# Weight loads over two queues, slice weights through a block-diagonal matrix, and edge constants loaded in the node stage

## The edit

The loads are split: five weight tiles are issued by ACT and counted by `first_in`; the others stay on SyncE behind x, and x's first piece comes in two halves. The slice weights are laid out over 128 partitions (two heads side by side) and multiplied with `ws_bd`, a 128 x 128 matrix with W_slice's transpose twice on its diagonal, so that there are 12 products of 128 columns where there were 24 of 64. They go into three PSUM tiles, and the score product into a fourth. The widening of b_x and the copy into w_cat are done by ACT; DVE finishes wct and bc behind the first three normalised tiles. In the last piece the residual rows are stored tile by tile. The edge stage's constants have their tiles in the outer scope and are loaded in the node stage, behind the second piece of x; the store of the empty list goes behind the first loads of residual rows.

```diff
--- before.py
+++ after.py
@@ -262,6 +262,13 @@
         emptied = sem("list_emptied")
         scan = ctx.enter_context(ExitStack())
         adj = sb("adj", [P, 2, N], c=scan)
+        payload = sb("payload", [P, 2, SPARE + 2], c=scan)
+        lane1, lane = sb("lane1", [P, P], c=scan), sb("lane", [P, 1], c=scan)
+        spare_no = sb("spare_no", [P, SPARE], c=scan)
+        fold_diag = sb("fold_diag", [P, FOLDS * P], c=scan)
+        consts = [(fold_diag[:], t["fold_diag"]), (we[:], t["We"]), (base[:], t["cand_base"]), (before[:], t["before"]),
+                  (tile_no[:], t["tile_no"]), (slot_no[:], t["slot_no"]), (row_no[:], t["row_no"]), (lane1[:], t["lane1"]), (lane[:], t["lane"]),
+                  (spare_no[:], t["spare_no"]), (payload[:, 0, SPARE + 1:], t["lane_up"]), (payload[:, 1, SPARE + 1:], t["lane_up"])]
         adj_in = [sem(f"adj_in{u}") for u in range(2)]
         consts_in = sem("a_consts_in")
 
@@ -273,10 +280,10 @@
             wr_t = sb("wr_t", [P, 2, C], c=c1)
             br = sb("br", [P, C], c=c1)
             be = sb("be", [P, H], c=c1)
-            wx = sb("wx", [G, H, C], c=c1)
-            ws_t = sb("ws_t", [G, G], c=c1)
-            bx = sb("bx", [G, H], c=c1)
-            bx_wide = sb("bx_wide", [G, H, P], c=c1)
+            wx = sb("wx", [P, H // 2, C], c=c1)
+            ws_bd = sb("ws_bd", [P, 2 * G], c=c1)
+            bx = sb("bx", [P, H // 2], c=c1)
+            bx_wide = sb("bx_wide", [P, H // 2, P], c=c1)
             bs = sb("bs", [P, G], c=c1)
             temp = sb("temp", [P, H], c=c1)
             x_sb = sb("x_sb", [P, NT, TAB], c=c1)
@@ -285,28 +292,32 @@
             row_out = sb("row_out", [P, TQ, ROW], c=c1)
             p_t = [ps(f"p_t{u}", [P, C], c1) for u in range(2)]
             p_h = [ps(f"p_h{u}", [P, ROW + H], c1) for u in range(2)]
-            p_r = [ps(f"p_r{u}", [P, C], c1) for u in range(2)]
+            p_r1 = c1.enter_context(nc.psum_tensor("p_r1", [P, S], F32))
+            p_r, p_z = [ps("p_r0", [P, C], c1), p_r1[:, 0:C]], p_r1
             p_w = ps("p_w", [P, S], c1)
             p_v = ps("p_v", [P, S], c1)
 
-            weights_in = sem("weights_in")
-            x_in = sem("x_in")
-            prep_pe, prep_dve = sem("prep_pe"), sem("prep_dve")
+            first_in, weights_in = sem("first_in"), sem("weights_in")
+            x_half_in, x_in = sem("x_half_in"), sem("x_in")
+            prep_pe, prep_dve, prep_act = sem("prep_pe"), sem("prep_dve"), sem("prep_act")
             xn_done, xt_done, xt_copied = sem("xn_done"), sem("xt_done"), sem("xt_copied")
             h_done, h_copied = sem("h_done"), sem("h_copied")
             r_done, r_added, br_added = sem("r_done"), sem("r_added"), sem("br_added")
             row_stored = [sem(f"row_stored{j}") for j in range(TQ)]
             residual_stored = sem("residual_stored")
             norm = Norm("first", x_sb)
-            loads = [
-                (ident[:], t["ident"]), (ones[:], t["ones"]),
+            loads_first = [
                 (w_nat[:], t["W"].rearrange("(b p) i -> p b i", p=P)),
                 (a_bd[:], t["a_bd"].rearrange("(b p) i -> p b i", p=P)),
+                (ident[:], t["ident"]),
                 (w_cat[:, :, 0:C], t["W_t"].rearrange("(b p) i -> p b i", p=P)),
                 (wr_t[:], t["Wr_t"].rearrange("(b p) i -> p b i", p=P)),
+            ]
+            loads = [
+                (bx[:], t["b_x_t"]), (ws_bd[:], t["W_slice_bd"]),
+                (wx[:], t["W_x"].rearrange("(b p) i -> p b i", p=P)),
                 (br[:], t["br"]), (be[:], t["be"]),
-                (wx[:], t["W_x"].rearrange("(h p) i -> p h i", p=G)),
-                (ws_t[:], t["W_slice_t"]), (bx[:], t["b_x_t"]), (bs[:], t["b_slice"]), (temp[:], t["temp"]),
+                (bs[:], t["b_slice"]), (temp[:], t["temp"]), (ones[:], t["ones"]),
             ]
             with nc.Block() as block:
                 @block.sync
@@ -324,12 +335,16 @@
                         sp.wait_ge(r_added, (q + 1) * TQ)
                         sp.dma_start(rr[:, ds(at, TQ), :], x_sb[:, ds(at, TQ), :]).then_inc(residual_stored, 16)
 
-                    load_piece(0)
+                    HALF = TQ // 2
+                    sp.dma_start(x_sb[:, 0:HALF, 0:C], xr[:, 0:HALF, :]).then_inc(x_half_in, 16)
+                    sp.dma_start(x_sb[:, HALF:TQ, 0:C], xr[:, HALF:TQ, :]).then_inc(x_in, 16)
                     for dst, src in loads:
                         sp.dma_start(dst, src).then_inc(weights_in, 16)
                     load_piece(1)
-
-                    def piece(q, more):
+                    for dst, src in consts:
+                        sp.dma_start(dst, src).then_inc(consts_in, 16)
+
+                    def piece(q, more, last=False):
                         if more:
                             load_piece(q + 2)
                         for j in range(TQ):
@@ -337,7 +352,12 @@
                             rows = rows if isinstance(rows, int) else sp.snap(rows)
                             sp.wait_ge(h_copied, q * TQ + j + 1)
                             sp.dma_start(node_table[ds(rows, P), :], row_out[:, j, :]).then_inc(row_stored[j], 16)
-                        store_piece(q)
+                            if last:
+                                at = q * TQ + j
+                                sp.wait_ge(r_added, at + 1)
+                                sp.dma_start(rr[:, at:at + 1, :], x_sb[:, at:at + 1, :]).then_inc(residual_stored, 16)
+                        if not last:
+                            store_piece(q)
                     if XQ > 2:
                         piece(0, True)
                     if XQ > 3:
@@ -345,31 +365,25 @@
                             piece(q, True)
                     for u in range(2):
                         sp.dma_start(adj[:, u, :], t["adj"][u * P:(u + 1) * P, :]).then_inc(adj_in[u], 16)
-                        piece(XQ - 2 + u, False)
+                        piece(XQ - 2 + u, False, u == 1)
                     for j in range(TQ):
                         sp.wait_ge(row_stored[j], 16 * XQ)
-                    sp.wait_ge(residual_stored, 16 * XQ)
+                    sp.wait_ge(residual_stored, 16 * (XQ - 1 + TQ))
 
                 @block.tensor
                 def _(pe):
-                    pe.wait_ge(weights_in, 16 * len(loads))
+                    pe.wait_ge(first_in, 16 * len(loads_first))
 
                     for c in range(2):
                         for b in range(2):
-                            mm = pe.matmul(p_w[:, c * 2 * H:(c + 1) * 2 * H], w_nat[:, b, c * P:(c + 1) * P],
+                            mm = pe.matmul(p_t[1][:, c * 2 * H:(c + 1) * 2 * H], w_nat[:, b, c * P:(c + 1) * P],
                                            a_bd[:, b, :], start=b == 0, stop=b == 1)
                     mm.then_inc(prep_pe, 1)
 
-                    pe.wait_ge(prep_dve, 1)
-                    for h in range(H):
-                        mm = pe.matmul(p_v[:, h * G:(h + 1) * G], bx_wide[:, h, :], ws_t[:], start=True, stop=True)
-                    mm.then_inc(prep_pe, 1)
-
-                    for c in range(2):
-                        pe.wait_ge(prep_dve, 3 + c)
-                        for h in range(H):
-                            mm = pe.matmul(p_w[:, h * G:(h + 1) * G], wx[:, h, c * P:(c + 1) * P], ws_t[:],
-                                           start=True, stop=True)
+                    pe.wait_ge(prep_act, 1)
+                    for out, by in ((p_v, bx_wide), (p_w, wx[:, :, 0:P]), (p_z, wx[:, :, P:C])):
+                        for b in range(H // 2):
+                            mm = pe.matmul(out[:, b * 2 * G:(b + 1) * 2 * G], by[:, b, :], ws_bd[:], start=True, stop=True)
                         mm.then_inc(prep_pe, 1)
                     def turn(tile, j):
                         pe.wait_ge(xn_done, tile + 1)
@@ -381,6 +395,10 @@
                     def products(tile, j):
                         u = j % 2
                         pe.wait_ge(xt_copied, tile + 1)
+                        if isinstance(tile, int) and tile == 0:
+                            pe.wait_ge(prep_act, 2)
+                        if isinstance(tile, int) and tile == 1:
+                            pe.wait_ge(prep_dve, 2)
                         wait(pe, h_copied, tile - 1)
                         wait(pe, r_added, tile - 1)
                         for b in range(2):
@@ -421,6 +440,12 @@
                             copy_features(q, j)
                             if j == 3 and not last:
                                 norm.root(act, q + 1)
+                    for dst, src in loads_first:
+                        act.dma_start(dst, src).then_inc(first_in, 16)
+                    act.wait_ge(weights_in, 16 * len(loads))
+                    nc.scalar.copy(bx_wide[:], bx[:].unsqueeze(2).broadcast_to([P, H // 2, P])).then_inc(prep_act, 1)
+                    act.wait_ge(prep_pe, 1)
```

(60 more changed lines are left out.)

## The computation

```python
n = x.shape[0]                                   # 8192 rows of 256
h = (x @ W.T).reshape(n, H, D)                   # H = 8, D = 32
s_src = jnp.einsum('nhd,hd->nh', h, a_src)
s_dst = jnp.einsum('nhd,hd->nh', h, a_dst)
attn = s_src[:, None, :] + s_dst[None, :, :]
attn = attn + adj_matrix[:, :, None] * We[:, 0] + be
...
return h_out + x @ Wr.T + br
...
xm = (x @ W_x.T + b_x).reshape(B, N, H, P).transpose(0, 2, 1, 3)
temp = jnp.maximum(temperature, 1e-06)
sw = jax.nn.softmax((xm @ W_slice.T + b_slice) / temp, axis=-1)
...
x = x + _L0_gnn_ref(_layernorm(x, axis=-1), adj, ...)
x = x + _L0_ffn_ref((_layernorm(x, axis=-1))[None], ...)[0]
```

## The kernel as it stood

| | us |
|---|---|
| median of 3 runs | 1965.26 |
| lowest and highest | 1962.48, 1967.92 |
| the profiled execution, its time | 1965.93 |
| its span in the trace | 1964.0 |
| PE busy in the span | 1714.9 (87%) |
| DVE busy in the span | 1595.8 (81%) |
| ACT busy in the span | 1249.6 (64%) |

### One profiled run, no edit

One profiled execution on the slowest core, in us unless ns is written; L12 is line 12 of the kernel. 1 busy time (PEld: TensorE's weight loads), 2 busy tenths in 40 slices (PEclk: granted clock), 3 DMA queues, 4 the chain that ended last, 5 costly groups with the idle time before them and its releaser, 6 DMA issues. The chain is left out here.

```text
span 1964.0 us, 24838 instructions
## 1 busy us (share of the span) xinstructions
PE 1714.9 (87%) x6018; PEld 1046.5 (53%) x6018; DVE 1595.8 (81%) x4486; ACT 1249.6 (64%) x1712; POOL 1191.4 (61%) x1015
## 2 busy tenths in 40 slices
PE   6996899999999999999999999748877978663998
PEld 5883355555555555555555555434333535433777
DVE  4662799999999999999999999868999999525112
ACT  1336888888888888888888888317766666321000
POOL 1332778878887888888877778742254747500710
PEclk9998899999999999999999999869999999866899
DMA  4676888998898888888899888324332411130476
GB/s 117 197 242 227 318 332 340 347 346 344 341 345 333 336 340 340 342 338 344 341 345 349 344 345 342 103 76 147 119 128 77 150 52 60 61 109 1 136 197 182
DMA packets 137019, 468.08 MB, mean 238 GB/s; under 512 B 26168, under 2 KB 87647, under 8 KB 128374
## 3 DMA queue, kind: packets, MB, share of 16 engines
q1 hardware_dynamic: 89426, 361.93, 48.9%
q0 software_dynamic: 38256, 96.42, 15.2%
q10 hardware_dynamic: 9216, 8.39, 1.2%
HBM read 436.53 MB, written 52.04 MB: 249 GB/s over the span
## 5 line engine op out<-in xcount | busy, mean ns | idle before, releaser
L703 POOL DMA_INDIRECT near<-node_table,column x640 | 793.4, 1240 | 217.8 <-issue 198.4
L605 PE MATMUL p_f<-adj,fold_diag 128*128 128x512 f32 x1024 | 488.8, 612 | 20.3 <-DMA payload<-in_lane_up 15.6
L669 ACT ACTIVATE seen<-adj 128x8192 bf16<-128x8192 f32 x64 | 450.0, 7031 | 51.8 <-DMA adj<-in_adj 41.7
L674 ACT ACTIVATE seen<-adj 128x8192 bf16<-128x8192 f32 x64 | 448.9, 7015 | 0.1
L605 PEld LDWEIGHTS p_f<-adj,fold_diag 128*128 128x128 f32 x1024 | 186.8, 193 | 212.1 <-issue 178.5
L618 PE MATMUL p_o<-near,ident 128*128 128x256 f32 x1280 | 296.8, 388 | 0.0
L618 PEld LDWEIGHTS p_o<-near,ident 128*128 128x128 f32 x1280 | 242.4, 193 | 31.4
L605 PE MATMUL p_f<-half,fold_diag 128*128 128x512 f32 x512 | 234.4, 600 | 0.0
L1247 ACT ACTIVATE ex<-logit,top 128x64 f32<-128x64 f32 x536 | 178.6, 336 | 18.9 <-DVE top L1174 18.5
L538 DVE TENSOR_TENSOR near<-near,w 128x1280 f32<-128x1280 f32 x128 | 190.2, 1488 | 0.1
L1413 POOL TENSOR_TENSOR slice_sum<-slice_sum,sw 128x512 f32<-128x512 f32 x66 | 85.2, 1291 | 172.2 <-DVE sw L1184 171.9
(11 more groups left out here) (306 smaller groups left out, 2822.9 us busy)
## 6 DMA issues: line engine op xcount, KB each, us to landing
adj<-in_adj SPq DMA_DIRECT2D x64, 4096.0 KB
slice_weights_t<-sw_t SPq DMA_DIRECT2D x67, 256.0 KB, 2.0
big<-slice_weights_t SPq DMA_DIRECT2D x67, 256.0 KB, 3.0
near<-node_table,column POOLq DMA_INDIRECT x640
node_table<-row_out SPq DMA_DIRECT2D x64, 132.0 KB, 3.4
residual_rows<-x_sb SPq DMA_DIRECT2D x8, 1056.0 KB, 5.4
resid<-residual_rows SPq DMA_DIRECT2D x64, 132.0 KB, 2.9
x_sb<-in_x SPq DMA_DIRECT2D x8, 1024.0 KB, 7.8
```

Of the source, the lines that this page charges most:

```text
L605: mm = pe.matmul(p_f[u][:, at], fold_diag[:, g * P:(g + 1) * P], src, start=j == 0, stop=j == FOLDS - PAIRS - 1)
L669: nc.scalar.activation(seen[:], adj[:, u, :], ACT.Sign, accum_out=count[:, tile:tile + 1]).then_inc(counted, 1)
L674: nc.scalar.activation(seen[:], adj[:, u, :], ACT.Abs, accum_out=total[:, tile:tile + 1]).then_inc(counted, 1)
L703: pool.indirect_dma_start(out=near[:, n * SLOTS + k, :], out_offset=None, in_=node_table, in_offset=bass.IndirectOffsetOnAxis(ap=by, axis= ...
```

## Expected

The stage behind the touched stretches was taken to run at its own rate (PE busy 780.86 of 800 us, DVE 792.84). Gains 9 + 3.5 + 7.4 = 20 us: 1965.3 - 20 = 1945 us, range 1939 to 1951.

## On the chip

Change in run time: -1.2%.

The changed kernel takes 1942.74 us (median of 4 runs, 1938.21 to 1945.48); the kernel before takes 1966.01 us (median of 4, 1962.48 to 1967.92). The ratio is 0.988, with a 95% interval of 0.9858 to 0.9903. That is 23.3 us less, inside the range of 1939 to 1951 us. The profiled execution took 1941.73 us, with a span of 1939.9 us and a mean granted clock of 0.951 of full speed.

A forecast was written before the change was run, and what follows sets the result against it.

The forecast's parts named there:

- the stages behind only shift everything by as much: Behind the three touched stretches: the stage runs at its own rate, so their gains shift everything behind by as much.
- The start: Before the node stage's tiles: PE free near 17.5 us, DVE's loop starting near 22 against 31.0; gain 9 us.
- The two queues: Weight loads at the start: nearly the same bytes issued by two queues, the last in near 11 us, against 13.54 before.
- The constants: Start of the edge stage: its constants are already there, so the first fold need not wait; gain 7.4 us.
- The fear that early constants would hold up the loads of x: Node stage: twelve constants queued ahead of the third piece of x could stall it, by 2 to 3 us at most.
- The end of the node stage: Last residual store, split by tile: its last part lands in 3.4 us, like a node_table store; gain 3.5 us.
- The clock: First fold of the edge stage: still begins after some 5 us of idle PE, so nothing counted for the clock.
- The way to slower that it named: Edge stage: granted clock stays lower for three more tiles, costing 48 us, 28 net, giving 1993 us; slower 0.01.

## Afterwards

### Why the prediction was right in its time and wrong in one of its steps

**The main cause.** The changed kernel is 23.3 us faster by its median (1942.7 against 1966.0 us) because the node stage gets to its tiles 11 us earlier (6.5 us of it by half as many slice products, through the block-diagonal matrix) and the first fold of the edge stage, which had waited for its constants, waits 7.2 us less. The last residual add of the node stage is at 152.1 us and not at 163.3, and the fold starts 0.2 us and not 7.4 us after the edge stage begins. At the first gather, GpSimd's first fetch of node rows, the changed kernel is 17.9 us ahead (182.3 against 200.2 us). The prediction said that the stages behind only shift everything by as much. That is borne out within their scatter and no closer: in this pair of traces the lead at the last exponential of the slice stage, 1500 us on, is 18.1 us, but a second trace of the kernel before has that event 4.2 us later than the first, and over eight traces the way there from the first gather took 1531.5 to 1541.1 us.

**The start: forecast 9 us, measured 11.1.** The prediction said that PE would be free of the weight products near 17.5 us and DVE in its loop near 22, 9 us earlier; the trace has 18.0 and 22.36, and the loop is 8.6 us earlier (30.95 before). With the products over 64 partitions again, 24 in place of 12 and all else as changed, the first residual add came at 29.9 us: the block-diagonal matrix with the loads that belong to it is worth 6.5 of the 11.6 us at that add (35.00 to 23.42; 11.1 us are left of them at the last one), and 5.6 us at the first gather. The remaining 5 us are the rest of what was changed at the start: no answer by DVE between the products, the first three tiles normalised ahead of the wait for them, and the new order of the loads. That part is the difference of two measurements, and its parts are not shown one by one. The missing 2 us were overlap that the sum left out: while DVE still finishes wct and bc, PE and ACT already take the first tile through, so that from DVE's loop to its first residual add there is 1.1 us (22.36 to 23.42) where there were 4.1 (30.95 to 35.00). Up to 0.9 us of those 4.1 were slower products: the first four of p_h, in the kernel before and then in the changed kernel, took 1.96 and 1.08 us, and from the second tile on both kernels have 1.08. The profile gives a granted clock of 1.00 for both, so what slowed them is open.

```profile
32.14 1.96 PE L387 MATMUL p_h<-w_cat,xn_t 128*128 128x272 f32 x4
```

```profile
19.47 1.08 PE L405 MATMUL p_h<-w_cat,xn_t 128*128 128x272 f32 x4
```

The Trainium skill, "TensorE: Matmul & The Clock Gate", section "LDWEIGHTS (loading the stationary operand)", says that a weight load costs by its columns and not by how many partitions are filled. The traces agree: 16 loads over 64 partitions took 3.49 us in the kernel before, 0.22 us each, and 8 over 128 partitions took 1.83 us in the changed kernel, 0.23 us each. The passes of the products, which hold these loads, took 3.67/16 = 0.23 and 1.91/8 = 0.24 us, the second with twice the columns of output, so that half as many products took half the time.

**The two queues: nothing.** The prediction had the weights, issued over two queues, come in near 11 us; they came at 12.1, and at 13.5 before. With all weights issued by SyncE they came at 11.9, and the first residual add stood at 23.3 us, so the second queue is not what brought them in earlier. With the slice weights over 64 partitions again, and two queues, they came at 13.1: most of the 1.5 us goes with the layout over 128 partitions, by one trace each. The Trainium skill, "DMA: Bandwidth & Descriptors", section "Issuing engines are not separate DMA queues", says that issuing from several engines saves only the time that the issue takes. Here not even that showed.

**The constants: forecast 7.4 us, measured 7.2.** With the twelve loads put back at the start of the edge stage, the first fold again waited 7.6 us, and the first gather was 8.0 us later. The fear that early constants would hold up the loads of x, by 2 to 3 us, did not come true: with them taken out of it the node stage ended at 162.0 us, no earlier than the changed kernel's 161.3.

**The end of the node stage: forecast 3.5 us, measured -0.9.** This is the step that failed. The prediction took the time from the last residual store to the end of the stage for the landing of that one large store, and gave the last part of a split store the 3.4 us that a node-table store takes to land by the median. But the tail behind the last add grew from 8.2 to 9.1 us. In the last 38 us of the node stage the transfers, not the store's size, set the pace. The windows view, of the kernel before and then of the changed kernel, from the issue of the first adjacency tile to the last landing (the last two columns are the DMA engines' busy share and GB/s):

```profile
132.50:170.50 38.00, 30.69 (x150) 25.05 (x148) 17.17 (x64) 10.82 (x30) 9.47 (x13) 0.95 0.99 363
```

```profile
121.50:160.30 38.80, 30.56 (x149) 24.93 (x147) 17.05 (x64) 10.69 (x30) 9.45 (x13) 0.94 0.97 356
```

Busy 0.99 and 0.97 of the time, at the same rate, the DMA engines move two adjacency tiles of 4 MB and then the stores behind them; they need 38.0 and 38.8 us for it. The stage's end is thus set by when the first adjacency load is issued: from there it took 38.9 and 39.0 us in two traces of the kernel before, 39.0 us with the store split alone, and 38.5 to 40.3 us in the changed kernel and the three made from it that keep the load where it was, so that the 0.9 us are within their scatter. With the store split alone the kernel took 1969.9 us against 1967.3, a ratio of 1.0011 (0.9998 to 1.0024), and its stage ended the same 8.2 us after the last add. With the second adjacency tile issued behind the stores, the stage ended 2.7 us after the last add in place of 9.1, and the first gather came 5.6 us earlier; from the first adjacency load to the end it was 33.4 us. The median of 3.4 us is over all 64 node-table stores; the 16 of them in the last 38 us of the kernel before had a median of 9.9 us to landing, behind the 4 MB loads. The figure was taken from a whole stage and used for its one stretch that differs.

**The clock.** The prediction counted nothing for it, on the ground that PE would idle some 5 us ahead of the first fold; PE idled 9.4 us there, as the tail had not become shorter. The way to slower that it named, the granted clock at its lower level for three more edge tiles, did not happen. Over the first fold the clock was 0.76 on average in the changed kernel and 0.72 in the kernel before, with 1.00 at its end in both, and the fold took 9.20 and 9.72 us. That is the 0.5 us between the lead of 17.4 us at the first fold and that of 17.9 at the first gather, and no more than scatter: with the store split alone the fold took 8.72 us.

**The sum: 17.9 us for 20, and a total that is nearer by luck.** Against the forecast terms of 9, 3.5 and 7.4 us stand 11.1, -0.9 and 7.2 us, 17.4 us at the first fold. The start was put too low by 2.1 us and the tail too high by 4.4 us, and the two misses partly cancel. That the predicted total of 1945 us came within 2.3 us of the median is luck on top of this: 5 to 6 us more appear in stages that the change does not touch, which the prediction did not foresee. Of these about 3 us come back in every trace. They lie between the last exponential of the slice stage and the first sum of the output stage: 97.4 to 97.5 us in three traces of kernels with the old start, 94.6 to 94.9 us in five with the new one. The larger part, some 1.8 us, is PE's clock at the first output products. The timeline of the kernel before and of the changed kernel:

```profile
1828.98 5.32 PE L1960 MATMUL p_y<-z_out,big 128*128 128x256 f32 x15 [1.78 <-PEq L1726]
1832.77 0.42 DVE L1974 TENSOR_TENSOR ob<-x,p_y 128x256 f32<-128x256 f32 x1 [9.40 <-PE p_y L1960]
```

```profile
1809.71 3.48 PE L1971 MATMUL p_y<-z_out,big 128*128 128x256 f32 x15 [1.78 <-PEq L1737]
1811.72 0.42 DVE L1985 TENSOR_TENSOR ob<-x,p_y 128x256 f32<-128x256 f32 x1 [7.32 <-PE p_y L1971]
```

From the first product to the first sum it is 3.79 us before and 2.01 us after. The granted clock over the 8.7 to 8.8 us that end with the first sum is 0.50, the lower level (1.2 GHz), all through in the kernel before, and 0.74 on average in the changed kernel, where it rises to the full level on the way (0.50 up to 1806 us, 1.00 from 1808 us on):

```profile
1824.00:1832.80 8.80, 7.02 (x17) 5.16 (x16) 0.03 (x1) 1.17 (x2) 3.65 (x6) 0.50 0.00 0
```

```profile
1803.00:1811.70 8.70, 5.91 (x20) 4.58 (x20) 0.84 (x2) 1.17 (x2) 1.82 (x3) 0.74 0.00 1
```

Why the clock rises a few microseconds sooner in all kernels with the new start is open. The last 3 us of the lead, 21.1 us at the first output sum and 24.1 at the end, come with the output loop, 122.1 us from first to last sum in the one trace and 118.5 us in the other. The unchanged kernel took 118.7 us for that loop in a second trace, so this difference is scatter and no effect of the change. So 17.9 and some 3 of the 23.3 us are found again from trace to trace; where the rest of the median's gain lies is not shown.

### What to carry to other kernels

Work on weights that stands ahead of the first tile can be worth nearly its whole length: fill all 128 partitions with two heads and a block-diagonal matrix (6.5 us at the first add here, 5.6 us at the first gather), take the other engine's answers out from between the products, and let the first tiles go through while the rest is finished. Load the next block's constants while the current block still runs (8.0 us here). Before cutting the last store of a block smaller, see what stands ahead of it. Here the DMA engines were busy 0.97 to 0.99 of the stretch: cutting the store gave nothing, and moving the 4 MB prefetch behind the stores brought the end 5.2 us nearer.

### What the runs showed of the hardware

Issuing a transfer can itself take long. With 4 MB of adjacency and several stores under way, SyncE's issue of one node-table store took 4.53 us, where one just before took 0.34 us. The timeline of the changed kernel, 144 to 151 us:

```profile
144.17 0.34 SPq L354 DMA_DIRECT2D node_table<-row_out  x1
...
146.17 4.53 SPq L354 DMA_DIRECT2D node_table<-row_out  x1
...
150.74 0.77 SPq L358 DMA_DIRECT2D residual_rows<-x_sb  x1
```

Cutting the stores makes 16 transfers out of 9 that have to pass that point; in the changed kernel the last one was issued at 155.38 us, 2.8 us after its data were there. With the adjacency tile behind the stores, no issue from 145 us on took more than 0.43 us. In the kernel before, with the same load ahead but one large residual store at the end, none of the last 24 issues of a node-table store took more than 1.21 us; with the store split alone one took 4.00 us.
